# A graph network on one core: twice the scratch memory for GpSimd's DMA descriptors, with four work tiles moved to make room

## The edit

The program is built with 32768 bytes of scratch memory for dynamic DMA; before, the default held. To make room, the arena shrinks from 28600 to 27100 numbers per partition, and the four chunk tiles are taken from the first 32 columns of the node tile. The operations on them stay.

```diff
-ARENA = 28600
+ARENA = 27100
...
         cB = Carve(arena)
-        diag8 = cB.take(NH, P)
-        masked = cB.take(NH, P)
-        weight = cB.take(NH, P)
-        weightT = cB.take(NH, P)
+        diag8, masked, weight, weightT = (nodes[:, t * NH:(t + 1) * NH, :] for t in range(4))
         kvb = cB.two(B, 2 * HID)
         qb = cB.two(B, HID)
...
-    nc = bacc.Bacc("TRN2", target_bir_lowering=False, num_devices=1)
+    nc = bacc.Bacc("TRN2", target_bir_lowering=False, num_devices=1, dynamic_dma_scratch_size=32768)
```

## The program it belongs to

```python
h = relu(layernorm(x))
# layer 0: attention over the edges, 8 heads of 16, then a feed-forward block
hn = layernorm(h) * g1 + b1
q, k, v = hn @ Wq + bq, hn @ Wk + bk, hn @ Wv + bv
e = sum(q[dst] * k[src]) / sqrt(16)          # per edge and head; each node has a loop too
alpha = softmax of e over the edges of one dst
agg = segment_sum(alpha * v[src], dst)        # 0 for nodes without edges
x1 = h + agg @ Wo + bo
x = x + x1 + gelu((layernorm(x1) * g2 + b2) @ W1 + bf1) @ W2 + bf2
# layer 1: sum over the neighbours, then two matmuls
h = relu(layernorm(x))
hs = (1 + eps) * h + segment_sum(h[src], dst)
out = x + relu(hs @ W1 + b1) @ W2 + b2
```

## The kernel as it stood

| | us |
|---|---|
| median of three runs | 5736.88 (5723.91 to 5739.88) |
| profiled execution, its own time | 5739.91 |
| its span | 5738.3 |
| POOL (GpSimd) busy | 3495.8 (61%) |
| DVE (VectorE) busy | 2783.7 (49%) |
| PE busy | 497.3 (9%) |
| ACT busy | 532.0 (9%) |
| DMA queue of GpSimd's indirect transfers | 20.4% of 16 engines' span |

### Its profile

How to read it: one execution, slowest core, us unless ns; L and a number is a source line. 1 busy time by engine, 2 the same in 40 slices (tenths; PEclk the granted TensorE clock), 3 DMA queues, 4 the chain that set the end, 5 groups by cost and what they waited for, 6 DMA issues and landing times.

```text
span 5738.3 us, 28859 instructions
## 1 busy us (share of the span) xinstructions
PE 497.3 (9%) x2321; PEld 360.8 (6%) x2321; DVE 2783.7 (49%) x7600; ACT 532.0 (9%) x1453; POOL 3495.8 (61%) x3637
## 2 busy tenths in 40 slices
PE   4510000000000000000007800000000000000005
PEld 3300000000000000000006600000000000000003
DVE  7525667667667667666667722222222222222223
ACT  4300000000000000000005610000000000000001
POOL 6775655556555555555545466666676666666654
PEclk8655555555555555555558955555555555555557
DMA  9974545545445545554443322222322232222323
GB/s 358 380 285 151 167 156 171 176 152 171 164 160 170 172 157 169 168 165 165 161 141 101 94 87 89 90 91 91 97 92 95 91 98 89 91 91 92 96 87 114
DMA packets 237347, 822.72 MB, mean 143 GB/s; under 512 B 67200, under 2 KB 93856, under 8 KB 187134
## 3 DMA queue, kind: packets, MB, share of 16 engines
q1 hardware_dynamic: 81500, 470.41, 21.7%
q0 software_dynamic: 139072, 331.82, 20.4%
q10 hardware_dynamic: 16738, 20.12, 1.0%
HBM read 461.49 MB, written 360.63 MB: 143 GB/s over the span
## 4 chain that ended last, share of the span: by engine, by line
issue 33%; DVE 24%; DVEq 17%; another core or an unknown queue 5%; PE 4%; POOL 2%; DMA 1%; ACT 1%; SPq 0%; ACTq 0%; POOLq 0%
DVEq L1801 9%; DVE arena L1803 7%; DVE arena L1649 6%; DVE ps L1533 5%; DVEq L1648 2%; DVEq L1532 2%; POOL arena L627 2%; PE ps L1250 2%; DVE arena L1578 2%; DVEq L116 1%; DVE arena L1596 1%; PE ps L1239 1%; DVEq L1576 1%; DVEq L1799 1%
## 5 line engine op out<-in xcount | busy, mean ns | idle before, releaser
L627 POOL DMA_INDIRECT arena<-kv_tab,idx x1568 | 1484.9, 947 | 1068.7 <-DVE ps L1635 551.5
L627 POOL DMA_INDIRECT arena<-h_tab,idx x1568 | 1490.0, 950 | 755.0 <-issue 506.7
L1803 DVE SCALAR_TENSOR_TENSOR arena<-arena 128x128 f32<-128x128 f32 x1568 | 554.5, 354 | 1669.3 <-issue 907.9
L1649 DVE SCALAR_TENSOR_TENSOR arena<-arena,ps 128x128 f32<-128x128 f32 x1568 | 533.8, 340 | 444.1 <-remote 321.7
L1533 DVE SCALAR_TENSOR_TENSOR ps<-ps,arena 128x128 f32<-128x128 f32 x1567 | 547.6, 349 | 302.4 <-remote 195.7
L627 POOL DMA_INDIRECT arena<-states,node_idx x196 | 191.6, 978 | 175.8 <-DVE node_idx L1748 93.2
L1578 DVE TENSOR_TENSOR arena<-arena,ps 128x512 f32<-128x512 f32 x392 | 266.1, 680 | 61.5 <-issue 49.2
L1209 PE MATMUL ps<-arena,ones 128*128 128x512 f32 x4 | 3.8, 1101 | 2624.0 <-DVE arena L1555 2624.0
L1596 DVE TENSOR_REDUCE arena<-arena 128x128 f32<-128x2048 f32 x98 | 223.4, 2279 | 6.8 <-remote 4.8
L1635 DVE TENSOR_TENSOR ps<-arena,ps 128x2048 f32<-128x2048 f32 x98 | 224.2, 2288 | 0.0
L1133 ACT COPY arena<-keep 128x16 f32 (+1 forms) x98 | 19.8, 203 | 2152.9 <-DVE arena L1803 1203.8
(11 more groups left out here) (228 smaller groups left out, 1840.1 us busy)
## 6 DMA issues: line engine op xcount, KB each, us to landing
states<-arena SPq DMA_DIRECT2D x98, 1152.0 KB
q_edges<-arena SPq DMA_DIRECT2D x98, 1024.0 KB
arena<-q_edges SPq DMA_DIRECT2D x98, 1024.0 KB
states<-arena SPq DMA_DIRECT2D x98, 1024.0 KB
arena<-kv_tab,idx POOLq DMA_INDIRECT x1568
arena<-h_tab,idx POOLq DMA_INDIRECT x1568
kv_tab<-arena ACTq DMA_DIRECT2D x14, 896.0 KB
arena<-h_tab SPq DMA_DIRECT2D x28, 448.0 KB, 5.6
```

What stands on the lines that cost most here:

```text
L627: pool.indirect_dma_start(to, None, tab, bass.IndirectOffsetOnAxis(ap=at, axis=0)).then_inc(done, 16)
L1649: nc.vector.scalar_tensor_tensor(st[:, b, :], st[:, b - 1, :] if b else carried, keepb[k][:, b:b + 1], weighed[:, b, :], ALU.mult, ALU.add)\
L1803: nc.vector.scalar_tensor_tensor(rows[k][:, b, :], before, keepd[k][:, b:b + 1], rows[k][:, b, :], ALU.mult, ALU.add).then_inc(sum_s, 1)
```

## Forecast, written ahead of the run

GpSimd's descriptor writing was taken to bound the h_tab stage: 20.4 us plus 2.3 us store wait per batch, 98 batches, 2.2 ms. Removing most likely about 3 us and adding nothing gave 5734 us, between 5706 and 5752.

## Measured

New time over old: 1.0089, so slower.

| | before | after |
|---|---|---|
| median | 5734.6 us (10 runs) | 5784.32 us (9 runs, 5773.51 to 5793.44) |
| ratio | | 1.0089, 95% interval 1.0075 to 1.0102 |
| profiled execution, its own time | 5739.91 us | 5783.35 us |
| its span | 5738.3 us | 5781.5 us |
| first edge stage, first to last gather of `kv_tab` | 2552.3 us | 2592.7 us |

The costliest groups on the page of the kernel after; the first three answer to the earlier trace rows.

A forecast was written before the change was run, and what follows sets the result against it.

The forecast's parts named there:

- Removed: 0 to 36 us; added: nothing.: Whole kernel: ring waits removed from the h_tab stage, at most 36 us, most likely about 3; nothing added.
- In steady flow the gap is 0.30 us, gather after gather.: h_tab stage: GpSimd's gap between gathers is 0.30 us against a mean of 0.323, leaving at most 36 us for ring waits.
- What it gains it waits away: kv_tab stage: GpSimd gains nothing from shorter gaps, as it waits 551.5 us for VectorE to free its buffers.
- VectorE's running sum is paced by the gathers' arrival: h_tab stage: GpSimd's gathers set the pace, 22.7 us per batch, and VectorE's sum follows their arrival.
- The second edge stage as the place where a gain would show: h_tab stage: GpSimd sets the pace with 1568 gathers, so removed ring waits, at most 36 us, would shorten it.
- The moved tiles cost nothing.: End of the first edge stage: masks in the node tile are read and written once, same operations; added time nothing.
- The way to slower named in the forecast: h_tab stage: descriptor writing takes 0.02 us more on each of 1568 gathers, 31 us, giving 5768 us; slower 0.12.
- the forecast's sign of a small ring: Any gather stage: a too small descriptor ring would show as GpSimd idle before a gather while old descriptors drain.

## Afterwards

### Why the prediction was wrong

Forecast was no change, 5734 us within 5706 to 5752; the kernel took 5784.32 us against 5734.6, 0.9% more. The main cause: with 16384 bytes of scratch, the size before, GpSimd pauses 13 times for 2.25 to 4.22 us in the first edge stage, ten of them in the middle of a run of gathers (a row of gathers 0.30 us apart, mostly 32 long), and VectorE, on which that stage waits, goes faster for it; with 32768 bytes these pauses are gone. With pauses put back by a wait at the same 13 places, in the changed kernel and with its large ring, the kernel took 5736.52 us; the same program without them took 5783.43 us.

- **"Removed: 0 to 36 us; added: nothing."** This was the sum of what the change takes away and puts in, and "added: nothing" is the step that failed: 40 us were added in the first edge stage. It counted a pause of GpSimd as time that can only be lost. In the first edge stage GpSimd idles over 1000 us anyway, so a pause costs nothing there, as the forecast said; but VectorE gains by it. Late in a run of gathers each register operation on VectorE's sequencer takes 700 ns in place of 40, and its steps start mostly 1.40 us apart in place of 0.26, while each step still lasts 0.35 us. After one pause of the kernel before, in batch 14, the steps were 0.26 us apart again at once and VectorE kept its full pace for about 8 us; after another, in batch 42, its two batches took 46.8 us in place of 53.2. Without the pauses the stage went from 2552.3 to 2592.7 us.
- **"In steady flow the gap is 0.30 us, gather after gather."** True of the three rows looked at, and of six batches in seven. The total of idle time was 0.023 to 0.03 us per gather above it, and this was taken for loop turns and batch starts for the most part. In the second edge stage 24 of the 36 us were the 13 pauses (27.8 us less 13 bare gaps of 0.30), the rest stood at batch starts. In the first edge stage they were 33 of the 47 us above bare gaps (37.4 us less 13 of 0.30).
- **"What it gains it waits away" in the first edge stage.** Right for GpSimd, whose idle time even grew by 39 us, and incomplete for the stage: the question was what VectorE does while GpSimd pauses.
- **"VectorE's running sum is paced by the gathers' arrival" in the second edge stage.** Half of it. Of the 1669.3 us that VectorE idled before the steps of that sum, 706.3 were waits for gathers and 907.9 were put down to issue. That was the sign ahead of the change that VectorE's own sequencer was late: it has 870 register operations over 0.3 us in this stage.
- **The second edge stage as the place where a gain would show.** The 13 pauses of 2.1 us there went away, and the profiled stage was 9.5 us shorter (2214.6 to 2205.2). No more can be made of it: kernels without those pauses had 2199.7 to 2219.7 us, and those with them 2208.2 and 2214.6.
- **The moved tiles cost nothing.** Right. With the four work tiles moved, every tile at its new address, and the ring at 16384 bytes, the kernel took 5734.45 us, ratio 0.9992 (0.9977 to 1.0007).
- **The way to slower named in the forecast**, descriptor writing that takes 0.02 us longer per gather, did not happen: 947 and 948 ns, 950 and 951 ns.

Shown, then, is that the pauses of GpSimd make the difference. What slows VectorE's sequencer late in a run is not shown. It is not the data path of the operations, whose durations stay at 0.34 to 0.36 us in both paces. Of the 1.40 us from one step to the next 0.70 are a slow register operation; what fills the other 0.70 the trace does not show. The Trainium skill, "SBUF — State Buffer", section "Who interferes with whom", describes contention of VectorE and GpSimd as one instruction blocked until the other has finished with a shared port; the traces do not settle whether that plays a part, but the 0.70 us that they do show sit in register operations, which move no data of a tile. SyncE's sequencer has slow register operations too, ScalarE's and GpSimd's none. SyncE's do not go with the time of the stage: 156 before, 103 after, and 196 in the fastest kernel, the one with a wait in the middle of each batch.

The Trainium skill, "Runtime: NRT & Kernel Launch", section "Instruction fetch mechanics", says that each sequencer streams its instructions in over a DMA queue of its own. A supply of instructions that falls behind would be a candidate, but as far as packets are recorded the traces speak against it. Their DMA tables list instruction packets as kinds of their own, and between 600 and 2900 us, inside the first edge stage, the kernel after has packets on these two queues alone:

```profile
q0 software_dynamic: 66507, 181.72, 26.6%
q1 hardware_dynamic: 24768, 191.64, 22.4%
```

The kernel before has no instruction packet in this window either. The changed kernel with GpSimd's loop written out over 14 batches and no pauses has 27 in the same window, and its first edge stage is about as long as that of the changed kernel, 2596.4 and 2592.7 us:

```profile
q14 instruction: 27, 0.22, 0.0%
```

Also open is why the ring pauses where it does. With 16384 bytes it does so before the second gather of every seventh batch; with 30720 and 32768 bytes there are only longer gaps at the start of a run, 14 batches apart; with 8192 bytes neither is seen. So the forecast's sign of a small ring, GpSimd idle before a gather, held at one size and not at half of it.

### What to carry to other kernels

A pause of an engine with time to spare is not always lost: before it is removed, look at what the other engines do during it, and compare the distance between their starts and not only their durations. Where a small excess of idle time over the usual gap is left, find the single gaps that make it. In this kernel VectorE's sequencer was slow late in each long unbroken run of gathers, and one wait of GpSimd in the middle of each batch, on gathers already issued, brought the changed kernel from 5784.32 us down to 5435.65 us. The same wait with the ring of before was not run.

### What was not expected of the hardware

- Register operations on VectorE's sequencer took 40 ns or 700 ns, by whether GpSimd was late in a run of gathers; the longest seen in the two edge stages took 1.43 us. SyncE's sequencer has slow ones too, ScalarE's and GpSimd's have none.
- The place and the presence of the pauses do not follow the size of the ring in any simple way: at 16384 bytes 13 in either edge stage, before the second gather of every seventh batch; at 8192, 30720 and 32768 none inside a run.
- Thirteen pauses of about 2.7 us shortened a stage by 45 us, nearly all of it by the seven that fell in the middle of a run, and 98 of about 3 us shortened it by 317 us.
